# Two conditions, the order of expert units and the number of ungated tiles in a sparse-routed expert stage

## The diff under test

The sort stores a fifth integer, 1 when the edges and the groups fit eight slots. In `run`, the rounds of slots 8 to 21 stand in a loop of their own under that flag. TensorE and ScalarE run six expert units ahead of slot 0. EARLY goes from 22 to 23, and the units after which ScalarE does the gates' three activations go from 78, 81, 84 to 84, 87, 89.

```diff
@@ -1347,6 +1347,8 @@
 TB = 4
 CW = 64
 NONE = float(1 << 22)
+CS = P * CW
+LIVE_SLOTS, GS = 8, 6
 
 
 def phase_sort(nc, D):
@@ -1360,7 +1362,7 @@
 
 
         count, sums = sb("count", [P, 2 + NPART]), sb("sums", [P, 2 + NPART])
-        total = sb("total", [P, 4], I32)
+        total, beyond = sb("total", [P, 5], I32), sb("beyond", [P, 2])
         edge_of = sb("edge_of", [1, 2])
         lanes, lanes_f = sb("lanes", [P, P, 2], BF16), sb("lanes_f", [P, P])
         upper, zeros = sb("upper", [P, P]), sb("zeros", [P, P], BF16)
@@ -1484,6 +1486,12 @@
             v.tensor_scalar(total[:, 2:3], sums[:, 1:2], -1.0, 1.0, ALU.mult, ALU.add)
             did(v.tensor_reduce(count[:, 0:1], sums[:, 2:], AXX, ALU.add))
             v.wait_ge(ordered, n)
+            v.tensor_scalar(beyond[:, 0:1], sums[:, 0:1], float(LIVE_SLOTS * CS), None, ALU.is_gt)
+            did(v.tensor_scalar(beyond[:, 1:2], count[:, 0:1], float(LIVE_SLOTS * GS // NBLOCK), None, ALU.is_gt))
+            v.wait_ge(ordered, n)
+            did(v.tensor_tensor(beyond[:, 0:1], beyond[:, 0:1], beyond[:, 1:2], ALU.max))
+            v.wait_ge(ordered, n)
+            v.tensor_scalar(total[:, 4:5], beyond[:, 0:1], -1.0, 1.0, ALU.mult, ALU.add)
             v.tensor_scalar(total[:, 3:4], count[:, 0:1], float(NBLOCK), None, ALU.mult).then_inc(known, 1)
             v.wait_ge(known, 1)
 
@@ -1608,23 +1616,22 @@
 
 NJ = M // ST
 
-CS = P * CW
 NCHUNK = EDGES // CS
 HE = NE + 1
 SUMS = GH * HE
 RES = GH + SUMS
 FAR = 1.0e30
 DECODE_STEPS, EDGE_STEPS = 2, 22
-GS = 6
 GROUP_CHUNKS = -(-GROUPS // GS) + (-(-GROUPS // GS)) % 2
 
 
 NQ = M // P
 HF = 2 * C
 FT = HF // P
-EARLY, LIVE_SLOTS = 22, 8
+EARLY = 23
+BEFORE = 6
 EARLY_UNITS = EARLY * NE
-HOOKS = (78, 81, 84)
+HOOKS = (84, 87, 89)
 
 
 def phase_tail(nc, D):
@@ -1640,7 +1647,7 @@
         H = [sb(f"H{u}", [P, FT, ST]) for u in range(2)]
         YS = [sb(f"YS{u}", [P, CH, ST]) for u in range(3)]
         ident = sb("ident", [P, P])
-        n_edges = sb("n_edges", [1, 4], I32)
+        n_edges = sb("n_edges", [1, 5], I32)
         counts = sb("counts", [P, P])
 
         def room(taken, name, shape, dt=F32):
@@ -1735,9 +1742,15 @@
                         with eng.If(i * (2 * GS) + g < groups):
                             group(i * GS + g // 2, g % 2)
 
-            with eng.Fori(from_slot // 2, GROUP_CHUNKS // 2) as i:
-                for u in range(2):
-                    chunk(i, u, group is not None)
+            none_beyond = eng.value_load(n_edges[0:1, 4:5], min_val=0, max_val=1)
+            if from_slot < LIVE_SLOTS:
+                with eng.Fori(from_slot // 2, LIVE_SLOTS // 2) as i:
+                    for u in range(2):
+                        chunk(i, u, group is not None)
+            with eng.If(none_beyond < 1):
+                with eng.Fori(LIVE_SLOTS // 2, GROUP_CHUNKS // 2) as i:
+                    for u in range(2):
+                        chunk(i, u, group is not None)
             with eng.If(GROUP_CHUNKS * CS - n < 0):
                 with eng.Fori(GROUP_CHUNKS // 2, NCHUNK // 2) as i:
                     for u in range(2):
@@ -2204,6 +2217,9 @@
                 with pe.If(slot * GS + x - groups < 0):
                     count((slot * GS + x) // 2, (slot * GS + x) % 2)
 
+            while a < BEFORE:
+                unit(a)
+                a += 1
             for slot in range(LIVE_SLOTS):
                 unit(a)
                 if slot:
@@ -2311,7 +2330,7 @@
 
 def build_program(nc, D):
     for name, shape, dt in (("t1", (B, C, HW), F32), ("cumT", (NS, NC_, NH, P), F32), ("ecumT", (NS, NC_, NH, P), F32), ("raw", (NS + 4, 4, ST), F32), ("rows", (NS + 4, 4, ST), F32),
-                            ("keys", (EDGES + 2,), F32), ("n_edges", (1, 4), I32), ("blocks", (EDGES,), F32),
+                            ("keys", (EDGES + 2,), F32), ("n_edges", (1, 5), I32), ("blocks", (EDGES,), F32),
                             ("x3F", (NJ, C, ST), F32), ("t2F", (NJ, C, ST), F32),
                             ("table", (M, GF + GH), F32), ("vtable", (M, GH), F32),
                             ("counts", (M,), F32), ("gates", (NE, M), F32),
```

## The computation

```python
h = (x_flat @ W_gat).reshape(M, HEADS, NUM_EXPERTS)          # M = 16384
e = leaky_relu(a_src[src] + a_dst[dst], 0.2)                 # 1048576 edges and one loop per node
ee = exp(e - segment_max(e, dst)[dst])
alpha = ee / (segment_sum(ee, dst)[dst] + 1e-16)
agg = segment_sum(h[src] * alpha[:, :, None], dst) + b_gat
scores = layernorm(agg).reshape(M, HEADS, NUM_EXPERTS).mean(1)
topk_s, topk_i = top_k(scores, 2)
w = softmax(topk_s)
for ei in range(4):
    g = where(topk_i == ei, w, 0.0).sum(-1)
    hh = gelu(x @ W1[ei] + b1[ei])
    out = out + g[..., None] * (hh @ W2[ei] + b2[ei])
```

## Where the time went without the edit

| | |
|---|---|
| median of three runs | 6337.31 us |
| the profiled execution, its own time | 6340.53 us |
| its span in the profile | 6338.7 us |
| TensorE (PE) busy | 5339.6 us, 84% |
| VectorE (DVE) busy | 3949.7 us, 62% |
| ScalarE (ACT) busy | 2127.9 us, 34% |
| GpSimd (POOL) busy | 1302.1 us, 21% |
| mean granted clock of TensorE | 0.903 of full speed |

### Profiler output for the unedited kernel

How to read it: one execution, slowest core, us unless ns; L and a number is a source line. 1 busy time by engine, 2 the same in 40 slices (tenths; PEclk the granted TensorE clock), 3 DMA queues, 4 the chain that set the end, 5 groups by cost and what they waited for, 6 DMA issues and landing times. The chain is left out here.

```text
span 6338.7 us, 61346 instructions
## 1 busy us (share of the span) xinstructions
PE 5339.6 (84%) x20843; PEld 2439.4 (38%) x20843; DVE 3949.7 (62%) x7267; ACT 2127.9 (34%) x3387; POOL 1302.1 (21%) x1066
## 2 busy tenths in 40 slices
PE   6999999996146889898898988379999990899999
PEld 2333333332133344343443434135555550344444
DVE  3666666664896788787888877146666650034555
ACT  1333233231003555555555555023332320232111
POOL 0000000000000011111111111388888800610000
PEclk9999999998567889898888988689999995999999
DMA  4234422202001233333333332211222210215675
GB/s 168 105 124 156 156 109 104 90 24 45 0 4 51 86 97 85 107 86 97 96 92 97 90 102 77 62 44 50 53 53 53 53 49 7 56 49 192 194 216 162
DMA packets 359431, 561.41 MB, mean 89 GB/s; under 512 B 112100, under 2 KB 186568, under 8 KB 358384
## 3 DMA queue, kind: packets, MB, share of 16 engines
q1 hardware_dynamic: 247848, 288.26, 15.8%
q0 software_dynamic: 77696, 200.59, 9.5%
q10 hardware_dynamic: 33480, 67.40, 2.9%
HBM read 310.46 MB, written 245.56 MB: 88 GB/s over the span
## 5 line engine op out<-in xcount | busy, mean ns | idle before, releaser
L2168 PE MATMUL tail_k_h<-tail_X,tail_w 128*128 128x512 f32 x2048 | 914.3, 599 | 92.8 <-ACT tail_H L2276 83.7
L1837 POOL DMA_INDIRECT tail_G<-table,tail_src_i x512 | 827.5, 1616 | 187.2 <-issue 154.2
L2276 ACT ACTIVATE tail_H<-tail_k_h,tail_b 128x512 f32<-128x512 f32 x512 | 349.0, 687 | 1089.3 <-PE tail_k_h L2168 1089.0
L2179 PE MATMUL tail_k_o<-tail_H,tail_w 128*128 128x512 f32 x1408 | 618.6, 592 | 0.0
L2168 PEld LDWEIGHTS tail_k_h<-tail_X,tail_w 128*128 128x128 f32 x2048 | 385.6, 191 | 567.6 <-issue 467.8
L1898 DVE TENSOR_TENSOR tail_hot<-tail_lanes,tail_digits 128x16384 bf16<-128x16384 bf16 x48 | 417.2, 8693 | 257.2 <-PE tail_k_counts L2156 249.7
L404 PE MATMUL conv_pH<-conv_Y,conv_ffn 128*128 128x512 f32 x1024 | 494.1, 614 | 4.4 <-DVE conv_Y L322 2.2
L1120 PE MATMUL ssm_k_y<-ssm_CB,ssm_xdt 128*64 128x128 f32 x2048 | 247.0, 332 | 225.2 <-DVE ssm_carried L922 225.2
L2179 PEld LDWEIGHTS tail_k_o<-tail_H,tail_w 128*128 128x128 f32 x1408 | 267.7, 190 | 337.3 <-issue 337.3
L550 ACT ACTIVATE conv_H<-conv_pH,conv_ffn_b 128x512 f32<-128x512 f32 x256 | 175.9, 687 | 468.8 <-PE conv_pH L404 468.5
L727 POOL DMA_INDIRECT vstart<-ssm_VT,ssm_first x128 | 138.6, 1083 | 810.7 <-DVE ssm_VT L1019 752.5
(11 more groups left out here) (386 smaller groups left out, 9021.0 us busy)
## 6 DMA issues: line engine op xcount, KB each, us to landing
running<-conv_nothing POOLq DMA_DIRECT2D x32, 3072.0 KB, 22.1
ssm_CB<-cumT SPq DMA_DIRECT2D x128, 512.0 KB, 5.0
early<-tail_YS ACTq DMA_DIRECT2D x88, 512.0 KB
tail_YE<-early SPq DMA_DIRECT2D x22, 2048.0 KB, 15.2
ssm_EB<-ecumT SPq DMA_DIRECT2D x224, 128.0 KB, 3.9
tail_ge<-gates SPq DMA_DIRECT2D x22, 1024.0 KB, 9.0
conv_X<-x POOLq DMA_DIRECT2D x16, 1024.0 KB
t<-conv_X SPq DMA_DIRECT2D x16, 1024.0 KB, 4.0
```

Source lines behind the costliest of these rows:

```text
L1837: pool.indirect_dma_start(G[u][:, c, :], None, D["table"], bass.IndirectOffsetOnAxis(ap=src_i[u][:, c:c + 1], axis=0), bounds_check=M - 1, ...
L2168: mm = pe.matmul(k_h[m % 3][:, :], w1[:, x, k, f * P:(f + 1) * P], X[j % 2][:, k, :], start=(k == 0), stop=(k == CH - 1))
L2179: mm = pe.matmul(k_o[o][:, :], w2[:, x, f, o * P:(o + 1) * P], H[x % 2][:, f, :], start=(f == 0), stop=(f == FT - 1))
L2276: act.activation(H[x % 2][:, f, :], k_h[m % 3][:, :], ACT.Gelu, bias=b1[:, x, f:f + 1]).then_inc(M_["gelu_in"], 1)
```

## On the chip

Faster: a run takes 3.9% less time than it did.

The changed kernel takes 6089.66 us (median of four runs, 6088.99 to 6092.35) against 6337.98 us beside it: a ratio of 0.9606, 95% interval 0.9594 to 0.9618, or 248 us less. The profiled execution has a span of 6087.5 us.

A forecast was written before the change was run, and what follows sets the result against it. The prediction took TensorE to set the end in the expert stage, so the change is worth what it takes out of TensorE's idle time: 6337 - 180 - 82 - 2 + 18 = 6091, say 6090 us, range 6068 to 6118.

The forecast's parts named there:

- Behind the slots: Behind the last slot TensorE waits 188.58 us for issue; one condition jumps over the empty rounds, 8 us remain, about 180 saved.
- 14 empty chunks stepped through by their conditions: Behind the last slot, what fills TensorE's 188.58 us of issue wait: seven rear rounds stepped through by their conditions alone.
- Two holes, whose gains add up: TensorE's idle stretches behind the last slot and ahead of slot 0: about 180 and 82 us, both subtracted in the sum.
- one tile's bias matmuls: In the late tiles: one late tile fewer takes 2 us of bias matmuls away.
- Six units run ahead of the slots: Ahead of slot 0: six units of 13.7 us fill TensorE's 82.83 us idle time, about 82 us off the work behind.
- Two ungated units fewer behind the slots: After the slots: 22 ungated units remain, late tiles begin 27 us sooner; the third hook, 13.7 us sooner, just keeps pace.
- Four late tiles that follow a tile with three joins: In the late tiles: wait for T plus slow batch cost 6 us once before; three more cost 18 us.
- The term of the waits: In the late tiles: three more waits for T with their slow batches add 18 us.
- the one of the hole: Behind the last slot: TensorE's 188.58 us issue wait shrinks to 8 us for remaining jumps, about 180 us saved.

## Review

### Why the time was right, and where the account behind it was not

The prediction was 6090 us, and 6089.66 were measured, against 6337.98 us for the kernel before. Its terms, one by one (a unit is one expert on one tile of 512 tokens; a hook is one of ScalarE's three activations for the gates):

- *Behind the slots, 188.58 us of idle time fall to 8: 180 us saved.* From the last batch of counts to the closing matmul it was 193.8 us before and 9.4 after, 184 us saved. The flag put alone on the kernel before gave 186 us (6155.4 us, ratio 0.9706). Right in size, 4 us too low.
- *That hole is 14 empty chunks stepped through by their conditions.* This step missed. The conditions are there, but most of the hole was TensorE's code being fetched again in every round: 61 packets of 16 KB in 189 us, nearly nine for each of seven rounds. With the untaken bodies cut from 64 matmuls to one, the same conditions took 42 us with one packet, and the kernel 6212.3 us. With full bodies and a never-entered block of 64 matmuls ahead of the loop they took 57 us with five packets (6205.7 us), and with a block of 128 matmuls again 192 us with 60 packets (6344.5 us, ratio 1.0004).
- *Two holes, whose gains add up.* For both changes together the sum came out; as a statement on the parts it was wrong. Units, tile and hooks without the flag took 6137.6 us, 204 us less and not the 66 us that their own terms give (82 for the first chunk and 2 for one tile's bias matmuls, less 18 for waits for T), because their code ahead of the loop also moved the loop against the packets and cut the hole behind the slots from 189 to 54.5 us. On top of the flag, where that hole is gone, they did give 66 us (6155.4 to 6089.7 us). So the flag is worth 186 us alone and about 48 us on top of the units (6137.6 to 6089.7), and the gains of 186 and 204 us make 248 us together and not 390. The sum held because the flag removes that hole whole, whatever it would have cost.
- *Six units run ahead of the slots fill the 82.83 us that TensorE waits at the first chunk: 82 us.* Right. TensorE now waits 1.46 us there; the slots begin and end within 3.5 us of where they did before, and the work behind is six units shorter.
- *Two ungated units fewer behind the slots just keep pace with the gates.* Right: no wait at the first late tile, and VectorE's wait for the third hook fell from 18.59 to 4.86 us. With 22 ungated tiles and earlier hooks TensorE waited 28.71 us there, and the kernel took 6104.0 us.
- *Four late tiles that follow a tile with three joins wait 6 us each for T (the tile that the result is added to) where one did: 18 us.* The place was right, the size too large. The waits for T were 5.71, 4.16, 2.98 and 0.69 us, and the batches behind them took 9.43, 8.77, 8.83 and 7.13 us against 7.13 undisturbed: 19.2 us in all, against 5.9 before, so 13 us and not 18. The waits shrink from one tile to the next, where I had taken all four for copies of the first.

The term of the waits was 5 us too high and the one of the hole 4 us too low, so both made the forecast too late. Against them the slots ended 2.7 us later than in the profile before, about 1 us is left over in the stretches behind them, and the medians differ by 248 us where the two profiled spans differ by 251. That these errors cancel to within 0.4 us is luck; so is it that a wrong cause of the hole did no harm, because the flag takes the whole loop away.

The main cause of the 248 us is thus that TensorE, which sets the end through the whole tail, lost two idle stretches: 189 us behind the slots became 3, and 83 us at the first chunk became 1.5. Of the larger one about 130 us had been an accident of where the loop's code lay: half a packet of code that never runs took them away as well (137 us off the kernel before).

### Why the loop's place counts

The loop meant here is the one that steps TensorE through the 14 empty chunks, two in each of seven rounds. In the slots of the kernel before, from 4166 to 5224 us, 41 packets of the queue that brought the 61 behind them held the code of 10,275 records of TensorE (5137 matmuls and 5138 weight loads), about 250 a packet:

```profile
q8 instruction: 41, 0.67, 0.3%
```

The twelve count bodies of one rear round hold 12 x 128 = 1536 records, so the loop is a little over six packets long, an estimate from these rows, and lies across seven packets or eight, by where it begins. Six units, put ahead of it, hold 6 x 64 = 384 records and so move it by about a packet and a half, an estimate in the same way; a block of 64 matmuls (128 records) moves it by half a packet. With full bodies the runs know two states only: five or six packets for all seven rounds (loop moved by a half or by one and a half), or nearly nine for each (not moved, or moved by a whole one). That a loop across one packet more no longer stays in TensorE's memory is my reading of these counts; the exact length at which it turns was not measured.

The Trainium skill, in "Runtime: NRT & Kernel Launch", section "Instruction fetch mechanics", states that an instruction memory is refilled in blocks of 16 KiB, and that a taken branch whose target lies outside the present window stalls the engine until the block has come. The trace agrees: 1.00 MB in 61 packets, 189 us of "issue". The same section puts TensorE's memory at 128 KiB, eight such blocks. A loop across seven would fit with one to spare and one across eight would fill it; that this is why the turn comes there is not shown by any run. The section also says that the memory is two lines with purely sequential prefetch. For TensorE the measurement here decides against that, for a loop of over six blocks, by the estimate above, ran seven rounds on five or six packets.

### What to carry to other kernels

An empty round of a loop is not free, and its price is not its conditions alone: read the instruction queue's packets in the stretch, and where their number grows with the rounds, one condition around the whole loop removes it, while shorter bodies or a few never-run instructions may do most of the same. When two changes are measured together, do not credit each with its idle stretch: anything that moves code can change the price of a loop behind it, so run the parts alone. And a hole on the engine that sets the end hides shorter holes on others: VectorE's 88 us showed only when TensorE's had gone.

### What the hardware showed that was not expected

- Two kernels that execute the same work but for one condition, one with 64 matmuls of code that is never entered, differ by 2.2% (6205.7 against 6342.3 us); 128 such matmuls change nothing (6344.5 us).
- While code is fetched the bandwidth is next to nothing: 7 GB/s over the 189 us, 3.1 us for each packet of 16 KB. That looks like one packet after the other, each waited for, which is a reading and not shown; the DMA share of 0.03 gives no sign of it.
- With only five packets fetched, TensorE passed 112 conditions in 57 us, 0.5 us each with their register work; with short bodies and one packet in 42 us.
- VectorE's empty rounds, 182 conditions, took 88 us; in the kernel before, 38 packets of 8 KB went over a second instruction queue between 5224 and 5318 us and none from there to 5413 us, which this study did not take apart.
- After the 189 us hole, over which the granted clock was 0.51 (the lower of its two levels, 1.2 GHz), the first batch of 16 took 8.87 us against 7.03 undisturbed. In the changed kernel TensorE ran one batch of counts between holes of 8.79 and 3.37 us, the granted clock was 0.50 in the 4.7 us behind them, and the batch took 9.84 us. The short hole saved nothing on the clock.
